# Two GraphSAGE layers on one core: four middle groups of edges per layer leave the gather ring, and three of their four blocks are fetched row by row by SyncE

**Profiler page.** One profiled execution on the slowest core, in us unless ns is written; L12 is line 12 of the kernel. 1 busy time (PEld: TensorE's weight loads), 2 busy tenths in 40 slices (PEclk: granted clock), 3 DMA queues, 4 the chain that ended last, 5 costly groups with the idle time before them and its releaser, 6 DMA issues.

```text
span 3175.5 us, 55770 instructions
## 1 busy us (share of the span) xinstructions
PE 2495.2 (79%) x11463; PEld 2041.9 (64%) x11464; DVE 1486.3 (47%) x3553; ACT 477.2 (15%) x1511; POOL 2315.0 (73%) x2439
## 2 busy tenths in 40 slices
PE   4787888888888888788756677778878878878876
PEld 2545667676677777676644566657767767757755
DVE  6777656665665555433333333333333333333332
ACT  2000100100100100100111121112112212212113
POOL 4757777777777777777747777777777777777775
PEclk8879999999999999899978889999989989999988
DMA  4445688687687688777755667757767757767743
GB/s 124 117 125 157 200 254 255 193 261 243 192 260 247 203 258 249 240 237 221 235 162 178 191 186 223 221 176 235 221 181 232 226 167 239 226 178 227 228 126 110
DMA packets 497280, 651.35 MB, mean 205 GB/s; under 512 B 185323, under 2 KB 415630, under 8 KB 493964
## 3 DMA queue, kind: packets, MB, share of 16 engines
q0 software_dynamic: 116736, 318.92, 33.7%
q1 hardware_dynamic: 298224, 254.51, 26.1%
q10 hardware_dynamic: 82204, 76.83, 8.0%
HBM read 579.62 MB, written 70.41 MB: 205 GB/s over the span
## 4 chain that ended last, share of the span: by engine, by line
POOL 38%; issue 20%; PE 19%; DVEq 8%; DMA 7%; DVE 5%; ACT 1%; PEld 0%; SPq 0%; ACTq 0%; PEldq 0%; POOLq 0%
POOL ring L445 38%; PE ps L537 11%; PE ps L614 4%; DMA ring<-z_rows,scol 4%; DMA ring<-in_x,scol 3%; DVEq L995 2%; PE psY L663 1%; DVE acc L975 1%; DVE oh L1073 1%; PE psB L588 1%; PE psY L647 1%; DVE oh L1020 1%; DVEq L1038 1%; DVEq L975 1%; DVEq L1166 1%
## 5 line engine op out<-in xcount | busy, mean ns | idle before, releaser
L537 PE MATMUL ps<-ring,oh 128*125 128x257 f32 (+1 forms) x4864 | 1322.1, 421 | 524.7 <-DMA ring<-z_rows,scol 264.4
L445 POOL DMA_INDIRECT ring<-in_x,scol x1216 | 1164.4, 958 | 433.8 <-issue 352.5
L537 PEld LDWEIGHTS ps<-ring,oh 128*125 128x125 f32 x4864 | 968.3, 206 | 781.2 <-issue 628.9
L445 POOL DMA_INDIRECT ring<-z_rows,scol x1216 | 1149.9, 946 | 400.0 <-issue 358.0
L975 DVE SCALAR_TENSOR_TENSOR acc<-ps,cf,acc x1224 | 535.9, 479 | 634.1 <-PE ps L537 396.0
L1020 DVE TENSOR_TENSOR oh<-dcol,ps 128x500 f32 x608 | 410.5, 675 | 309.5 <-issue 211.9
L614 PE MATMUL ps<-scratch 128*125 128x257 f32 (+1 forms) x2000 | 490.4, 393 | 9.4 <-DMA scratch<-counts 6.9
L614 PEld LDWEIGHTS ps<-scratch 128*125 128x125 f32 x2000 | 465.5, 296 | 32.7 <-DMA scratch<-counts 7.3
L1376 ACT ACTIVATE work<-psT,b2c 128x125 f32<-128x125 f32 x200 | 62.0, 362 | 1161.2 <-PE psT L711 1152.4
L588 PE MATMUL psB<-oh 128*128 (+1 forms) x546 | 166.5, 403 | 81.0 <-DVE oh L1073 73.6
L1335 ACT COPY work<-psY 125x256 f32<-125x256 f32 x100 | 37.2, 372 | 1241.8 <-PE psY L647 1241.8
(11 more groups left out here) (140 smaller groups left out, 1149.3 us busy)
## 6 DMA issues: line engine op xcount, KB each, us to landing
scratch<-counts SPq DMA_DIRECT2D x200, 312.5 KB
scratch<-in_x SPq DMA_DIRECT2D x114, 512.0 KB
scratch<-z_rows SPq DMA_DIRECT2D x114, 512.0 KB
counts<-scratch SPq DMA_DIRECT2D x25, 1250.0 KB
ring<-in_x,scol POOLq DMA_INDIRECT x1216
ring<-z_rows,scol POOLq DMA_INDIRECT x1216
scratch<-in_x SPq DMA_DIRECT2D x114, 128.0 KB
scratch<-z_rows SPq DMA_DIRECT2D x114, 128.0 KB
```

The source lines that it names most:

```text
L445: pool.indirect_dma_start(ring[:, slot, b, 0:D], None, rows_dram, bass.IndirectOffsetOnAxis(scol[:, n - C0:n - C0 + 1], 0)).then_inc(rows[ ...
L537: mm = pe.matmul(psA[0:WN, bass.ds(bank, W)], oh[:, slot, b, :], ring[:, slot, b, 0:W], start=(b == 0), stop=(b == nb - 1))
```

**Old kernel.**

| what | value |
|---|---|
| time of the profiled execution | 3177.32 us |
| its span | 3175.5 us |
| TensorE matmul busy | 2495.2 us (79%) |
| GpSimd busy, instructions | 2315.0 us (73%), 2439 |
| VectorE busy | 1486.3 us (47%) |
| chain that ended last, by engine | GpSimd 38%, issue 20%, PE 19%, DVE queue 8%, DMA 7%, DVE 5% |
| gathers issued by GpSimd | 1216 per layer, mean 958 and 946 ns |
| data moved | 651.35 MB, 205 GB/s |

**Reference program.**

```python
def sage(x, W_l, b_l, W_r):
    agg = segment_sum(x[src], dst, 12500)
    deg = segment_sum(ones(200000), dst, 12500)
    return (agg / maximum(deg, 1)[:, None]) @ W_l + b_l + x @ W_r

h = relu(sage(x, W1_l, b1, W1_r))
h = relu(sage(h, W2_l, b2, W2_r))
return layernorm(x + h @ W3 + b3)      # eps 1e-5, over the last axis
```

**Change tried.** The ring now takes 300 groups per layer. The four middle groups (`G1` to `G1 + 3`) go through a buffer of their own, `lone`, one group at a time. SyncE reads the source indices of their first three blocks from an SBUF row into registers and issues one DMA of one row (1 KB) for each edge: 384 per group, 3072 in all. GpSimd issues only the fourth block, by one indirect DMA. In the first two bodies of four of the stages, VectorE marks the lone group, TensorE multiplies it into `psD`, and VectorE adds it. SyncE's row DMAs stand between its other loads: in stage 0 of layer 1 ahead of three of the stores of counts, later 80 at the beginning of a stage and 17 after each step. The bodies that wait for loads of rows beyond the fifth window are packed: two bodies now take six such steps each (four before), and one body is gone at the end of layer 1. The scratch for dynamic DMAs is set to 8192. The marks of when a window ends (`D_POS`) give the lone groups position 200.

```diff
+LONE = HW - 1
+G1 = G0 + (NGG - LONE) // 2
+BY_ROW = GB - 1
+LONE_POS = 200
+    d[:, D_POS + G1:D_POS + G1 + LONE] = LONE_POS
+        lone = sb("lone", [P, GB, RW])
+        lone_oh = sb("lone_oh", [P, GB, WN])
...
 # SyncE
+            def lone_rows(rows_dram, l, k, j0, j1):
+                if j0 == 0 and l * LONE + k:
+                    sp.wait_ge(s_lone_mm, l * LONE + k)
+                for j in range(j0, j1, len(regs)):
+                    n = min(len(regs), j1 - j)
+                    sp.load(regs[0:n], edge_rows[k][:, j:j + n])
+                    for e in range(j, j + n):
+                        at = sp.snap(regs[e - j], min_val=0, max_val=N - 1)
+                        sp.dma_start(lone[e % P:e % P + 1, e // P, 0:D], rows_dram[bass.ds(at, 1), :]).then_inc(
+                            s_lone_row[e // P], 16)
...
             for f in range(PARTS):
+                if f in (0, 2, 4):
+                    lone_rows(x, 0, 0, *{0: (0, 160), 2: (160, 320), 4: (320, BY_ROW * P)}[f])
                 store_part(0, f)
...
-                    fallback(x, 2, 8)
+                    fallback(x, 2, 12)
...
+                if w + 1 < LONE:
+                    lone_rows(x, 0, w + 1, 0, 80)
                 for t in range(2, STEPS):
                     load_step(x, w, t)
...
+                    if w + 1 < LONE:
+                        lone_rows(x, 0, w + 1, *some(80 + 17 * (t - 2), 17))
...
 # GpSimd
-                for g in range(NGG):
+                late = [8] + [(4 if l == 0 else -8) + STAGE * k + STAGE // 2 for k in range(1, LONE)]
+                for g in range(NGG - LONE):
+                    if g in late:
...
+                        pool.indirect_dma_start(
+                            lone[:, GB - 1, 0:D], None, rows_dram,
+                            bass.IndirectOffsetOnAxis(scol[:, n - C0:n - C0 + 1], 0)).then_inc(s_lone_pool, 16)
...
 # TensorE (waits for the rows and the mark, then)
+                for b in range(GB):
+                    mm = pe.matmul(psD[0:WN, 0:W], lone_oh[:, b, :], lone[:, b, 0:W],
+                                   start=(b == 0), stop=(b == GB - 1))
+                mm.then_inc(s_lone_mm, 1)
...
                     with pe.Fori(0, 2):
-                        four(general=(0, 1, 2, 3))
+                        four(general=(0, 1, 1, 2, 3, 3))
...
-                with pe.Fori(0, STEPS // 4 + (1 if l else -2)):
+                with pe.Fori(0, STEPS // 4 if l else 2):
...
 # VectorE
+                v.tensor_tensor(lone_oh[:], cols, at, ALU.is_equal).then_inc(s_lone_oh, 1)
...
+                v.wait_ge(s_lone_mm, n)
+                v.wait_ge(s_ad[l], cv)
+                lone_add(l, *place).then_inc(s_lone_ad, 1)
...
-    nc = bacc.Bacc("TRN2", target_bir_lowering=False, num_devices=1)
+    nc = bacc.Bacc("TRN2", target_bir_lowering=False, num_devices=1, dynamic_dma_scratch_size=8192)
```

More of the change, by code:

```diff
@@ L69 @@
 STAGE = 48
-TAIL_GROUPS = NGG - 4 - STAGE * (HW + 1) - STEPS + 8
+LONE = HW - 1
+G1 = G0 + (NGG - LONE) // 2
+BY_ROW = GB - 1
+LONE_POS = 200
+TAIL_GROUPS = NGG - LONE - 4 - STAGE * (HW + 1) - 8
 assert STEPS == 4 * PARTS and CD * CH == WN and 2 * FG >= CH and TAIL_GROUPS == 0
@@ L200, in build @@
         NH = HW * CH
-        tables = sb("tables", [65, NGG * 4], I32)
+        tables = sb("tables", [98, NGG * 4], I32)
         tab = tables[0:1, :]
@@ L204, in build @@
         win = tables[64:65, 0:NW + 1]
+        edge_rows = [tables[96 + k // 2:97 + k // 2, k % 2 * GB * P:(k % 2 + 1) * GB * P] for k in range(LONE)]
         eps = sb("eps", [P, 1])
@@ L290, in build @@
         s_kept = sem("s_kept")
+        s_lone_row = [sem(f"s_lone_row{b}") for b in range(BY_ROW)]
+        s_lone_pool, s_lone_idx, s_lone_oh, s_lone_mm, s_lone_ad = (
+            sem(n) for n in ("s_lone_pool", "s_lone_idx", "s_lone_oh", "s_lone_mm", "s_lone_ad"))
         s_x, s_dg, s_mean, s_T, s_tc, s_M1, s_h, s_M2, s_zb, s_z = (
@@ L348, in _ @@
             sp.dma_start(row2, g_dram[3:5].rearrange("(o a) t g -> o a (t g)", o=1)).then_inc(s_gd, 16)
+            for k in range(LONE):
+                e = (G1 + k) * GB * P
+                sp.dma_start(edge_rows[k], src[e:e + GB * P].rearrange("(o e) -> o e", o=1)).then_inc(s_lone_idx, 16)
             def blocks(to, rows_dram, j0, n, s):
@@ L388, in store_part, with some @@
                 sp.dma_start(a_dram[w * PARTS + PORD[f]], scratch[:, n % 2 * JP * PW:(n % 2 + 1) * JP * PW]).then_inc(s_kept, 16)
+            regs = [sp.alloc_register(f"sp_edge{k}") for k in range(32)]
+            def lone_rows(rows_dram, l, k, j0, j1):
[8 more added lines that the diff above has]
+                            s_lone_row[e // P], 16)
+            def some(j, n):
+                return min(j, BY_ROW * P), min(j + n, BY_ROW * P)
             def fallback(rows_dram, t0, t1):
@@ L395, in _ @@
             sp.wait_ge(s_set, 1)
+            sp.wait_ge(s_lone_idx, 16 * LONE)
             for f in range(PARTS):
+                if f in (0, 2, 4):
+                    lone_rows(x, 0, 0, *{0: (0, 160), 2: (160, 320), 4: (320, BY_ROW * P)}[f])
                 store_part(0, f)
@@ L414, in _ @@
                     store_part(w + 1, PARTS - 1)
-            fallback(x, 8, STEPS)
+            fallback(x, 12, STEPS)
             for q in range(2):
                 sp.wait_ge(s_zd[q], 16 * (NW // 2))
-            fallback(z_dram, 0, STEPS)
+            for t in range(STEPS):
+                fallback(z_dram, t, t + 1)
+                lone_rows(z_dram, 1, 0, *some(16 * t, 16 if t < STEPS - 1 else P))
             for w in range(HW):
@@ L421, in _ @@
                     load_step(z_dram, w, t)
+                    if w + 1 < LONE and t:
+                        lone_rows(z_dram, 1, w + 1, *(some(0, 80) if t == 1 else some(80 + 17 * (t - 2), 17)))
         @block.gpsimd
@@ L427, in _ @@
             pool.memset(ring[:, :, :, D:RW], 1.0).then_inc(s_ring1, 1)
+            pool.memset(lone[:, :, D:RW], 1.0).then_inc(s_ring1, 1)
             ready = 0
@@ L432, in _ @@
                         pool.wait_ge(s_zd[q], 16 * (NW // 2))
-                for g in range(NGG):
+                late = [8] + [(4 if l == 0 else -8) + STAGE * k + STAGE // 2 for k in range(1, LONE)]
+                for g in range(NGG - LONE):
+                    if g in late:
+                        k = late.index(g)
+                        n = (G1 + k + 1) * GB - 1
+                        if l * LONE + k:
+                            pool.wait_ge(s_lone_mm, l * LONE + k)
+                        if l == 0 and ready < len(src_parts):
+                            ready = len(src_parts)
+                            pool.wait_ge(s_cp, ready)
+                        pool.indirect_dma_start(
+                            lone[:, GB - 1, 0:D], None, rows_dram,
+                            bass.IndirectOffsetOnAxis(scol[:, n - C0:n - C0 + 1], 0)).then_inc(s_lone_pool, 16)
                     slot = g % R
@@ L491, in _ @@
             pe.matmul(psS[0:1, 1, 0:NGG], onec, t1[:, G0:], start=True, stop=True).then_inc(s_tp, 1)
-            pe.wait_ge(s_ring1, 1)
+            pe.wait_ge(s_ring1, 2)
             pe.wait_ge(s_w, 16 * 9)
@@ L506, in _ @@
             for r in (fin_x, lin):
+                pe.reg_mov(r, 0)
+            lone_row = [pe.alloc_register(f"pe_lone_row{k}") for k in range(4)]
+            lone_at, lone_n, lone_rows, lone_turn, lone_due = (
+                pe.alloc_register(f"pe_{v}") for v in ("lone_at", "lone_n", "lone_rows", "lone_turn", "lone_due"))
+            for r in (lone_n, lone_rows, lone_turn):
                 pe.reg_mov(r, 0)
@@ L640, in fallback, with next_lone, lone_product @@
                 pe.sem_inc(s_xused, 1)
+            def next_lone():
+                pe.load(lone_row, tab[0:1, bass.ds(pe.snap(lone_at, min_val=0, max_val=(NGG - 1) * 4), 4)])
+                pe.reg_add(lone_at, lone_at, 4)
+            def lone_product(l):
+                W = RW if l == 0 else D
+                pe.reg_mov(lone_due, 0)
+                pe.reg_add(lone_n, lone_n, 1)
+                pe.reg_add(lone_rows, lone_rows, 16 * P)
+                pe.reg_add(lone_turn, lone_turn, 16)
+                n = pe.snap(lone_n, min_val=1, max_val=2 * LONE)
+                landed = pe.snap(lone_rows, min_val=16 * P, max_val=2 * LONE * 16 * P)
+                turned = pe.snap(lone_turn, min_val=16, max_val=2 * LONE * 16)
+                passes = lone_row[2]
+                dense_free()
+                for b in range(BY_ROW):
+                    pe.wait_ge(s_lone_row[b], landed)
+                pe.wait_ge(s_lone_pool, turned)
+                with pe.If(pe.snap(unit) < pe.snap(passes)):
+                    with pe.Fori(1, pe.snap(passes, min_val=1, max_val=NW)):
+                        pe.wait_ge(s_ohx, pe.snap(extra, min_val=1, max_val=1 << 24))
+                        for b in range(GB):
+                            mm = pe.matmul(psD[0:WN, 0:W], lone_oh[:, b, :], lone[:, b, 0:W],
```

(100 more changed lines are left out.)

**Predicted.** The prediction took GpSimd's issue of gathers to bound both layers: 24 fewer gathers save 29.9 us, less 1, 3 and 4 us, leaving 22 us. It forecast 3154 us, with a range of 3144 to 3173 us.

**Effect.** Run time went up by 8.2%.

The changed kernel takes 3440.88 us (median of nine runs, 3418.61 to 3453.90), against 3179.64 us for the kernel before in the same comparison (ten runs, 3175.85 to 3183.04). The ratio is 1.0818 (95% interval 1.0795 to 1.0841): 8.2% slower. The profiled execution has a span of 3433.0 us and a granted clock of 0.885, against 3175.5 us before.

What follows compares the result with a forecast made beforehand.

Steps and rivals of the forecast that it cites:

- The bound by GpSimd: In both layers GpSimd's issue of gathers sets the pace, at 1.246 us each, with only 87.5 us of waits for TensorE.
- The saving of about 30 us, 22 after deductions: Across both layers, 24 gathers fewer at 1.246 us spare GpSimd 29.9 us, of which 22 us should shorten the time.
- The deductions of 8 us: Taken off: 1 us in layer 2 for tests and a lone product, 3 us in layer 1, 4 us for bodies with six loads.
- SyncE has the room: In dense steps SyncE issues 17 rows in 6 us of 10 us, beside 1.5 us of loads, so dense loads are hardly late.
- The strongest way to the other side: A row costs over 0.5 us, dense steps come late in seven stages, about 3210 us; slower by over 0.2%: chance 0.12.
- Six row loads per packed body: In packed bodies, twelve loads of rows instead of eight in 40 us should cost 4 us more.

**Why the prediction was wrong.**

**Main cause.** The changed kernel is 261 us slower because SyncE, which before had spent some 2790 of 3176 us waiting for others, now sets the pace of the dense steps, in which it loads rows and counts for TensorE to multiply. Per step it issues three big DMAs (1.5 us), 17 rows (7.0 to 7.4 us) and one load of 17 row numbers from SBUF into registers. Three of four such loads begin at a word that isn't a multiple of four and take 3.66 us or more; the fourth mostly takes 1.4 us. A step with a long load is 12.5 us and more, and steps follow each other at 13.1 us where they came at 10.3 us before. The loads of the dense steps come late, TensorE waits for them (307 us idle ahead of these products instead of 9), the ring is freed late, and GpSimd waits 385.1 us for TensorE instead of 87.5 us. With all row DMAs kept and the register loads taken away (a single one left) the kernel took 3181.3 us, the time of the kernel before (3181.1 us in that comparison). With all register loads kept but begun at multiples of 16 words (slices of 96 + 18 x 16 rows instead of 80 and 17 per step) it took 3209.1 us, against 3175.4 us for the kernel before in that comparison.

**The bound by GpSimd.** The prediction read GpSimd as the bound of both layers, 1.246 us per gather. For the kernel before the rows bear that out, but with no room behind it: an engine that sets the pace by so little gives nothing when it is relieved, as the next point shows.

**The saving of about 30 us, 22 after deductions.** This step failed too, by itself. With the rows fetched by a few plain DMAs, so that SyncE costs nothing, the kernel took 3178.5 us against 3181.1 us, ratio 0.9994 (0.9985 to 1.0004): no gain that can be measured. The 29.9 us were sized rightly: in a profile of a usual run of that kernel (3178.6 us) GpSimd worked and issued 31.7 us less. The deductions of 8 us were the term that was too small: GpSimd waited 29.1 us longer for TensorE, 116.6 us instead of 87.5, and the stretch after the last gather grew by 3.6 us. The longer waits are spread over both layers, 15 us in the first and 14 us in the second, where the prediction had taken off 7 us and 1 us. In a profile of the fastest run of the same kernel (3169.5 us) these waits grew by 12.5 us only. In the usual run TensorE waited less for gathered rows (278.6 us instead of 348.2) but longer for VectorE's marks (130.8 us instead of 101.8) and for its adds (59.5 instead of 47.3), so part of what holds it up is VectorE. Which of the moved products, marks or adds does it stays open.

**SyncE has the room.** The prediction said that SyncE could issue the rows within a dense step, and this is the step that gave the wrong sign. The prediction took 0.35 us for a row, from a small DMA of 0.25 us, and 6 us for 17; measured are 0.42 us and 7.0 to 7.4 us. That miss alone is harmless, as the 3181.3 us with the rows and without the register loads show. What was missing is the register load: the diff has it in plain sight (`sp.load(regs[0:n], ...)`), and it was lumped into 0.1 us of "register work" per row instead of being a term of its own, which turned out 3.7 us in three of four steps. With it, the sum against a step of some 10 us is 12.5 us.

**The strongest way to the other side.** The prediction named dense steps coming late because 17 rows and the loads exceed 10 us, TensorE and GpSimd standing still, and 3210 us, with a chance of 0.12. That is what happened, by another term (the register load; a row took 0.42 us, under the 0.5 us of that rival), and the price was far too low. Six stages carry rows, where the prediction counted seven. From the first lone product (the product of a group fetched by row) to the fourth, the three stages of layer 1 took 886.0 us together (343.9 to 1229.9), against 736.9 us in the kernel with the rows and without the register loads (342.4 to 1079.3), some 50 us each; the three of layer 2 took 829.4 us against 728.9 us, some 33 us each. Together that is 249.6 us of the 253.0 us between the two spans.

**Six row loads per packed body.** The prediction gave 4 us to the bodies that now wait for six loads of rows and not four. GpSimd's waits for TensorE between 1290 and 1540 us were 10.2 us before (3.9 + 6.3) and, with SyncE out of the way, 14.7 us (3.4 + 11.3) in the fastest run and 17.6 us (6.3 + 11.3) in a usual one: 4.5 to 7.4 us, a little more than was given.

**What to carry to other kernels.**

An engine that only issues DMAs has a budget too: before work is moved to it, add up its instructions over the shortest interval in which it must serve others, register loads from SBUF as a term of their own, and compare with that interval, not with the stage's average. "Hardly busy" in the page says nothing of SyncE, since its issues and register loads are not counted as busy; its own timeline does. And where row numbers are loaded into registers in slices, cut the slices so that each begins at a multiple of four words (16 in the kernel measured here); this choice alone decided some 230 us. And where a second engine follows the pace-setting one closely, a saving on the first is not yet a saving of time: 31.7 us less of GpSimd's work gave no gain that could be measured.

**What the runs showed of the hardware that was not expected.**

- How long a load of row numbers from SBUF into SyncE's registers takes depends on where it begins. Loads of 17 words took 1.45 to 1.49 us from a multiple of four words (29 of 30 loads) and 3.63 us or more from elsewhere (72 loads), with the loads ahead of the big DMAs; a load of 15 words from elsewhere took 3.3 us. Loads of 16 words from a multiple of 16 took about 1.2 us, and loads of 32 words from such a place 2.1 us. Why a load from elsewhere is long, these runs do not tell. The Trainium skill, "DMA: Bandwidth & Descriptors", section "Latency and other measured facts", gives a tensor load a floor of about 600 ns; no load of row numbers here came near it, the shortest was 1.13 us.
- A second term is a store of counts issued right before such a load. In the changed kernel loads from a multiple of four words took 2.7 to 4.0 us there (three loads) and 1.40 us in the median behind the loads of a step (27 loads); from elsewhere they took 6.5 to 9.4 us there (nine loads). With slices of 96 + 18 x 16 rows 12 loads in that place took 2.7 to 4.1 us, the others mostly 1.17 us.
- 1536 single-row DMAs of 1 KB per layer, each with its address from a register, do not disturb the big loads of the same queue: 3181.3 against 3181.1 us (with 32 different rows fetched again and again). The price of one is SyncE's 0.42 us: 0.23 us for the DMA, 0.044 and 0.029 us for two register operations, and the rest between them.
